# Bias rows as full-height products: ones against quadrant selectors

## The chip, the cores and the metric

The kernel runs on the 8 cores of one Trainium2 chip. Each core works on its own 4 of the 32 batches, with a copy of all weights, and no core talks to another. The metric is the device time of the slowest core, in microseconds; the median of the runs counts. TensorE (PE) multiplies, VectorE (DVE), ScalarE (ACT) and GpSimd (POOL) work on elements, and SyncE (SP) starts the transfers.

## The reference

Three layers follow each other on x (32 batches, 64 tokens, 512 features), each as x plus a function of the normalised x:

- a cross-attention over a context of 512 rows of 256 features, with query, key and value projections that have biases: `q = x Wq + bq`, `k = ctx Wk + bk`, `v = ctx Wv + bv`, softmax of `q k^T`, times v;
- a linear attention of 16 heads with `Q = ln(x Wq + bq)`, `K = ln(x Wk + bk)`, `V = ln(x Wv + bv)`, `phi_Q = tanh(Q Wfq + bfq) + 1`, `phi_K = tanh(K Wfk + bfk) + 1`, a probe softmax over the keys, and an MLP `gelu(a W1 + b1) W2 + b2` with 2048 hidden features;
- a mixture of 8 experts, whose gates are made doubly stochastic by 8 Sinkhorn rounds and whose rows are chosen by top-k per expert.

Six of the bias vectors are the matter here: `bv` of the cross-attention ("x_bv"), and `bq`, `bk`, `bv`, `bfk` and `b2` of the second layer. Each is 512 long, lies along the columns of its product, and is to be added to all rows of two tiles of 128 tokens.

## The kernel before

A core has 256 token rows, as two tiles t = 0, 1 of 128. Weights stream in as units of 128x1024 float32 (512 KB): SyncE loads one into `stage`, ScalarE rounds it to the high half in `ring` (L544), and GpSimd or VectorE subtracts that to get the low half (L405). A product of float32 accuracy is then three products of halves: `moving` (L1161) has the weights as the moving operand, 128x512 at a time, and `stationary` (L1140) as the stationary one. Every engine runs its own list in the order in which it is written out by hand, and semaphores tie the lists together; no scheduler moves anything.

The biases for `moving` products are added on TensorE by `add_bias` (L1150), as one more product into the same PSUM bank. The host puts each bias twice, into rows 0 and 1 of a quadrant of 32 partitions: biases 0 to 3 (x_bv, bq, bk, bv) into quadrants 0 to 3 of the first 512 columns, biases 4 and 5 (bfk, b2) into quadrants 0 and 1 of the second. ScalarE (L603) scales all 128 rows by `bias_sign`, which is 1 in the first row of a quadrant, -1 in the second and 0 in the others, and rounds. VectorE (L823) adds the raw value in the second row, so that the second row holds what the rounding lost. All other rows hold zeros. The product is then a stationary of two rows of ones, from `ones_r`, times the two rows of the bias. `ones_r` is a copy by ScalarE (L597) of the constant `ones`, after a wait for the constants (`in_const`).

There are twelve such products: two of x_bv (one for each tile) in the cross-attention, and two each of bq, bk, bv, bfk and b2. Around them TensorE's list has, in this order: transposes of the probabilities (L1115), the probabilities times the context (L1249, half the columns of the array), transposes of the attended rows, values (L1161 from `oT`), the projections to queries, keys and values (L1161 from `xT`), their transposes, the probe's logits (L1297, a quarter of the columns), the features (L1140 from `qT`, L1161 from `kT`), keys by values (L1329), by queries (L1341), the first products of the MLP (L1352), and then the MLP.

GpSimd's list in the first 45 us: two inverse roots for the first norm (L472, L474), the low halves of units 0, 2, 3 and 4 (L405), the inverse root of tile 0's second norm, units 5 and 6, and the inverse root of tile 1. The softmax of the cross-attention goes over VectorE (L799 to L801, the largest score and the exponent's shift `abias`) to ScalarE (L577, the exponential).

Of the kernel before, what the change touches and what calls it, by code (L numbers as in the profile page):

```python
# [6 lines left out]
B, NQ, D = 32, 64, 512  # L7
BC = B // CORES
NK, KD = 512, 256
H, DH = 16, 32  # L10
MLP = 2048
E, SLOTS = 8, 8
P = 128
# [58 lines left out]
QUADS = 4  # L72
# [51 lines left out]
def build(nc, d, out):  # L124
    fp32 = mybir.dt.float32
    f32r = mybir.dt.float32r
    bf16 = mybir.dt.bfloat16
    u32 = mybir.dt.uint32
    ALU = mybir.AluOpType
# [6 lines left out]
    with ctx:  # L136
        def sb(name, shape, dt=fp32):
            return ctx.enter_context(nc.sbuf_tensor(name, shape, dt))

        def sem(name):  # L140
            return ctx.enter_context(nc.semaphore(name))
# [3 lines left out]
        c = {n: cst[:, a:b] for n, (a, b) in CONST_COLS.items()}  # L145
# [7 lines left out]
        xn = sb("xn", [P, T, D])  # L153
        bias_raw = xn[:, :, :].rearrange("p t f -> p (t f)")
        bias = sb("bias", [P, 2 * D], f32r)
        ones_r = sb("ones_r", [P, P], f32r)
        idle = sb("idle", [P, 512], bf16)
        probs = sb("probs", [P, T, NK])
        pT = sb("pT", [P, T, KC, P])
# [21 lines left out]
        at = [0]  # L181
# [132 lines left out]
        def tile_cols(t):  # L314
# [4 lines left out]
        in_ident, in_const, in_cols, in_rows, in_bias = (  # L319
            sem(n) for n in ("in_ident", "in_const", "in_cols", "in_rows", "in_bias"))  # L320
# [10 lines left out]
        dve_chain, pool_chain = sem("dve_chain"), sem("pool_chain")  # L331
        zeroed, idle_ready = sem("zeroed"), sem("idle_ready")
        bias_high, bias_ready, vec_high, vec_pairs = (sem(n) for n in ("bias_high", "bias_ready", "vec_high", "vec_pairs"))
        gs_mm, raw_mm, raw_ready, mean_ready = (sem(n) for n in ("gs_mm", "raw_mm", "raw_ready", "mean_ready"))
        xn_added, res_ready = [sem(f"xn_added{t}") for t in range(T)], sem("res_ready")
        xT_mm, xT_hi, xT_lo = sem("xT_mm"), sem("xT_hi"), sem("xT_lo")
# [123 lines left out]
        @block.gpsimd  # L460
        def _(pool):
            count = [0]

            def edge(ins):

                ins.then_inc(pool_chain, 1)
                count[0] += 1
                return count[0]

            def rsqrt(n, t):  # L470
                pool.wait_ge(mv_ready[n], t + 1)
                v = edge(pool.tensor_scalar(var_eps[n][:, t:t + 1], mv[n][:, t, 1:2], LN_EPS, None, ALU.add))  # L472
                pool.wait_ge(pool_chain, v)
                pool.tensor_tensor(rstd[n][:, t:t + 1], var_eps[n][:, t:t + 1], minus_half[:, :], ALU.pow)\  # L474
                    .then_inc(rstd_ready[n], 1)

            done = [0]

            def lows(upto):
                for u in split_upto(upto)[done[0]:]:  # L480
                    if u in POOL_UNITS:
                        low(pool, u).then_inc(lo_pool, 1)
                done[0] = len(split_upto(upto))

            def add_norm(t):

                pool.wait_ge(norm_ready["x1"], t + 1)
                pool.tensor_tensor(res[:, t, :], res[:, t, :], xn[:, t, :], ALU.add).then_inc(xn_added[t], 1)

            v = edge(pool.memset(minus_half[:, :], -0.5))  # L490
            pool.memset(pm[:, :, :, :], 0.0).then_inc(zeroed, 1)
            pool.wait_ge(pool_chain, v)
            for t in range(T):
                rsqrt("x", t)
            lows(4)
            rsqrt("x1", 0)
            lows(6)
            rsqrt("x1", 1)
            pool.wait_ge(pv_mm, T)
            pool.memset(sv[:, :, :, P:KVW], 1.0).then_inc(ones_set, 1)  # L500

            def residual(t):

                pool.wait_ge(norm_ready["o"], t + 1)
                pool.wait_ge(xn_added[t], 1)
                pool.tensor_tensor(res[:, t, :], res[:, t, :], on[:, t, :], ALU.add).then_inc(res_ready, 1)

            rsqrt("q", 0)
            lows(8)
            rsqrt("k", 0)  # L510
            lows(9)
            rsqrt("q", 1)
            lows(12)
            rsqrt("k", 1)
            lows(10)
            rsqrt("v", 0)
            lows(11)
            rsqrt("v", 1)
            add_norm(1)
            lows(U_W1[3])  # L520
            lows(U_W1[3] + 1)
            rsqrt("o", 0)
            lows(U_W1[3] + 3)
            rsqrt("o", 1)
            residual(0)
            residual(1)
            pool.wait_ge(unit_mm, finished(U_W1[EARLY - 1]))
            pool.memset(won, 0.0).then_inc(won_zeroed, 1)
            lows(U_EXP - 1)
            for t in range(T):  # L530
                rsqrt("y", t)

        @block.scalar
        def _(act):
# [58 lines left out]

            highs(3)
            cross_probs(0)
            act.wait_ge(in_const, 16)
            act.copy(ones_r[:, :], c["ones"])  # L597
            probs_copy(0)
            cross_probs(1)

            act.wait_ge(in_bias, 16 * QUADS)
            for i in range(2):
                act.activation(bias[:, i * D:(i + 1) * D], bias_raw[:, i * D:(i + 1) * D], ACT.Copy, scale=c["bias_sign"])\  # L603
# [501 lines left out]
        def _(pe):  # L1105
# [39 lines left out]
            def add_bias(out_, n, first=True):  # L1145

                i = BIASES.index(n)
                at, q = i // QUADS * D, i % QUADS * DH
                pe.wait_ge(bias_ready, i // QUADS + 1)
                pe.matmul(out_, ones_r[q:q + 2, :], bias[q:q + 2, at:at + D], start=first, stop=False)  # L1150

            def moving(u, out_, x, first=False, last=True, between=lambda k: None, ready=lambda l: None):

# [472 lines left out]
```

## Time and profile before

| | us |
|---|---|
| timed runs | 172.1, 174.17, 174.48 |
| median of them | 174.17 |
| the profiled execution, whole | 173.0 |
| its span on the slowest core (core 2) | 171.2 |
| spans of the other cores | 168.8 to 170.7 |
| TensorE busy, of the span | 160.5 (94%) |
| VectorE, ScalarE, GpSimd busy | 107.4, 68.9, 60.7 |
| the twelve bias products (L1150), busy | 5.5 |

The profile is of one execution, on the slowest core. Times in a row are from the start of the span. A row of the timeline gives the start, the length, the engine, the line and the operation, the output and the inputs, then rows by columns of the operands; idle time before it and what ended it stands in brackets. The ends of TensorE's products are modelled and overlap with the next one, so the distance of two starts tells what a product holds the engine for. The granted clock of TensorE was 1.00 in all cores but core 2, where its mean was 0.985, with the lower level in the first 20 us.

### The profile page before, as it was taken

To read this page: it belongs to the slowest core of one execution; us is meant where nothing else is said; L and a number is where in the kernel's file an instruction comes from. 1 tells how busy PE (TensorE), PEld (TensorE's weight loads), DVE (VectorE), ACT (ScalarE), POOL (GpSimd) and SP (SyncE) were. 2 spreads that over 40 slices of the span, in tenths; PEclk is the share of its full clock that TensorE was granted. 3 is DMA by queue.
4 is the path that set the end of the run, shared out by engine and by line. 5 is a ranking of instruction groups with operands and counts; after the bars stand their busy time and mean duration, and the time that the engine had idled before them with its cause. 6 is when DMAs were issued, how large, how long until landed. Compare 5 with 4: busy or idle time off the path is not lost.

```text
span 171.2 us, 2734 instructions; the slowest of 8 cores (168.8 to 171.2 us)
## 1 busy us (share of the span) xinstructions
PE 160.5 (94%) x1039; PEld 126.0 (74%) x1039; DVE 107.4 (63%) x245; ACT 68.9 (40%) x128; POOL 60.7 (35%) x57
## 2 busy tenths in 40 slices
PE   7959998989999999997899999999999999998992
PEld 2549963547778789974788989998888867876471
DVE  1549215456699998738375866689755527567952
ACT  2082236843534661851907864386501122000130
POOL 1456041199379793937282160550001010000000
PEclk9996999999999999999999999999999999999998
DMA  5899999999999966062320347489996000000003
GB/s 135 253 351 273 362 342 339 355 325 298 345 360 331 319 213 209 6 152 93 126 97 28 126 131 239 146 300 290 279 357 225 0 4 0 0 0 0 4 0 123
DMA packets 8380, 32.24 MB, mean 188 GB/s; under 512 B 1064, under 2 KB 1448, under 8 KB 7856
## 3 DMA queue, kind: packets, MB, share of 16 engines
q1 hardware_dynamic: 8368, 32.07, 57.9%
q8 instruction: 8, 0.13, 0.3%
q14 instruction: 4, 0.03, 0.1%
HBM read 31.54 MB, written 0.52 MB: 187 GB/s over the span
## 4 chain that ended last, share of the span: by engine, by line
PE 84%; DMA 4%; DVE 4%; ACT 3%; issue 1%; SPq 1%; POOL 0%; DVEq 0%; ACTq 0%
PE banks L1161 38%; PE banks L1140 18%; PE banks L1352 7%; PE banks L1115 5%; DMA stage<-in_weights 4%; PE banks L1504 2%; PE banks L1150 2%; PE banks L1249 2%; PE banks L1525 1%; PE banks L1341 1%; PE banks L1490 1%; PE banks L1236 1%; PE banks L1419 1%; PE banks L1221 1%; ACT xn L655 1%
## 5 line engine op out<-in xcount | busy, mean ns | idle before, releaser
L405 POOL TENSOR_TENSOR ring<-stage,ring 128x1024 fp32r<-128x1024 f32 x18 | 44.1, 2451 | 34.2 <-ACT ring L544 34.2
L544 ACT CAST ring<-stage 128x1024 fp32r<-128x1024 f32 x31 | 31.7, 1058 | 10.7 <-DMA stage<-in_weights 10.7
L1161 PE MATMUL banks<-ring,xT 128*128 128x512 f32 x120 | 31.0, 402 | 0.0
L1161 PEld LDWEIGHTS banks<-ring,xT 128*128 128x128 f32 x120 | 21.5, 188 | 4.7 <-issue 0.5
L1140 PE MATMUL banks<-xT,ring 128*128 128x256 f32 x168 | 22.7, 296 | 1.9 <-ACT xT L551 1.9
L1140 PEld LDWEIGHTS banks<-xT,ring 128*128 128x128 f32 x168 | 22.3, 204 | 3.0 <-ACT ring L544 2.7
L1161 PE MATMUL banks<-ring,gT 128*128 128x512 f32 x96 | 23.6, 394 | 0.0
L1161 PEld LDWEIGHTS banks<-ring,gT 128*128 128x128 f32 x96 | 17.5, 188 | 3.3
L405 DVE TENSOR_TENSOR ring<-stage,ring 128x1024 fp32r<-128x1024 f32 x13 | 17.2, 1344 | 0.8 <-ACT ring L544 0.7
L687 ACT ACTIVATE area<-banks,cols 128x256 f32<-128x256 f32 x16 | 6.7, 473 | 12.1 <-PE banks L1140 10.8
L769 DVE TENSOR_TENSOR xT<-banks,xT 128x256 fp32r<-128x256 f32 x16 | 5.9, 419 | 8.0 <-ACT xT L551 7.8
L1140 PE MATMUL banks<-qT,ring 128*128 128x256 f32 x72 | 9.4, 286 | 0.0
L1140 PEld LDWEIGHTS banks<-qT,ring 128*128 128x128 f32 x72 | 8.8, 191 | 0.2 <-issue 0.2
L994 DVE CAST gT<-area 128x512 fp32r<-128x512 f32 x8 | 4.2, 527 | 6.2 <-ACT area L687 6.2
L551 ACT CAST xT<-banks 128x256 fp32r<-128x256 f32 x16 | 5.1, 382 | 6.9 <-PE banks L1115 6.9
L472 POOL TENSOR_SCALAR var_eps_y<-mv_y 128x1 f32<-128x1 f32 x2 | 0.4, 223 | 20.3 <-DVE mv_y L743 20.3
L712 ACT COPY area<-banks 128x320 f32<-128x320 f32 x2 | 0.9, 427 | 14.7 <-PE banks L1490 14.7
L1161 PE MATMUL banks<-ring,kT 128*128 128x512 f32 x24 | 6.3, 406 | 0.0
L1111 PE MATMUL banks<-idle 128*128 128x512 bf16 x12 | 4.6, 548 | 1.2 <-DVE idle L776 1.2
L995 DVE TENSOR_TENSOR gT<-area,gT 128x512 fp32r<-128x512 f32 x8 | 5.5, 693 | 0.3
L1150 PE MATMUL banks<-bias,ones_r 2*128 2x512 f32 x12 | 5.5, 496 | 0.0
L1161 PEld LDWEIGHTS banks<-ring,kT 128*128 128x128 f32 x24 | 4.3, 188 | 1.4 <-issue 0.7
(204 smaller groups left out, 251.0 us busy)
## 6 DMA issues: line engine op xcount, KB each, us to landing
stage<-in_weights SPq DMA_DIRECT2D x38, 512.0 KB, 10.7
area<-in_ctxT SPq DMA_DIRECT2D x1, 2048.0 KB, 16.2
area<-in_ctx SPq DMA_DIRECT2D x2, 1024.0 KB, 19.0
rows<-in_rows SPq DMA_DIRECT2D x1, 2048.0 KB, 29.0
rows<-in_weights SPq DMA_DIRECT2D x4, 512.0 KB, 8.9
area<-in_weights SPq DMA_DIRECT2D x2, 512.0 KB, 11.8
res<-in_x SPq DMA_DIRECT2D x2, 256.0 KB, 3.2
probs<-in_weights SPq DMA_DIRECT2D x1, 512.0 KB, 11.8
```

The source lines that it names most:

```text
L405: return eng.tensor_tensor(half(u, 1), stage[:, in_stage(u), :], half(u, 0).bitcast(fp32), ALU.subtract)
L544: act.copy(half(u, 0), stage[:, in_stage(u), :]).then_inc(hi_split, 1)
L551: act.copy(dst[:, 0, 2 * i:2 * i + 2, tile_cols(t)], split(bank(bk), DC)[:, 2 * i:2 * i + 2, :])\
L687: ins = act.activation(g32[:, u % 2, o, :], bank(H1_BANKS[u % 4])[:, o * TOK:(o + 1) * TOK], ACT.Gelu, bias=b1c[:, f:f + 1])
L769: dve.tensor_tensor(dst[:, 1, 2 * i:2 * i + 2, tile_cols(t)], split(bank(bk), DC)[:, 2 * i:2 * i + 2, :], dst[:, 0, 2 * i:2 * i + 2, tile_ ...
L995: dve.tensor_tensor(gT[:, u % G_SLOTS, 1], g32[:, u % 2], gT[:, u % G_SLOTS, 0].bitcast(fp32), ALU.subtract)\
L1111: pe.matmul(bank(bk), idle[:, 0:P], idle[:, :], start=True, stop=True)
L1115: ins = pe.transpose(bank(bk)[:, k * P:(k + 1) * P], in_(k), ident)
L1140: ins = pe.matmul(outs[o], half(u, w)[:, at:at + P], x[:, l, k, :], start=(done[o] == 0), stop=(done[o] == len(PARTS) * DC - 1))
L1150: pe.matmul(out_, ones_r[q:q + 2, :], bias[q:q + 2, at:at + D], start=first, stop=False)
L1161: ins = pe.matmul(out_, x(l, k), half(u, w)[:, k * D:(k + 1) * D], start=(first and k == 0 and n == 0), stop=(last and k == 1 and n == len ...
L1352: ins = pe.matmul(bank(H1_BANKS[u])[:, o * TOK + t * P:o * TOK + (t + 1) * P], native(U_W1[u])[:, at:at + P], raw_T[:, t, k, :], start=(k ...
```

## The change

The two rows of ones are gone. In their place stand four stationaries `quad_of[:, q, :]` of 128x128, each with ones in the 32 rows of quadrant q and zeros elsewhere. `add_bias` multiplies all 128 rows of the bias tile by the selector of its quadrant; the rows that aren't the bias's are zero in one factor or the other. GpSimd makes the selectors from two constants after its third low half, with a wait for the constants of its own, and TensorE waits for the one that it uses. ScalarE no longer copies the ones; its wait for the constants stands after the second exponential.

```diff
-        ones_r = sb("ones_r", [P, P], f32r)
+        quad_of = sb("quad_of", [P, QUADS, P], f32r)
...
+            def quads():
+
+                pool.wait_ge(in_const, 16)
+                for q in range(QUADS):
+                    pool.tensor_scalar(quad_of[:, q, :], c["ones"], c["block_mask"][:, P + q:P + q + 1], None, ALU.mult)\
+                        .then_inc(quads_ready, 1)
+
...
             for t in range(T):
                 rsqrt("x", t)
+            lows(3)
+            quads()
             lows(4)
             rsqrt("x1", 0)
...
             cross_probs(0)
-            act.wait_ge(in_const, 16)
-            act.copy(ones_r[:, :], c["ones"])
             probs_copy(0)
             cross_probs(1)
 
+            act.wait_ge(in_const, 16)
             act.wait_ge(in_bias, 16 * QUADS)
...
                 i = BIASES.index(n)
-                at, q = i // QUADS * D, i % QUADS * DH
+                at, q = i // QUADS * D, i % QUADS
                 pe.wait_ge(bias_ready, i // QUADS + 1)
-                pe.matmul(out_, ones_r[q:q + 2, :], bias[q:q + 2, at:at + D], start=first, stop=False)
+                pe.wait_ge(quads_ready, q + 1)
+                pe.matmul(out_, quad_of[:, q, :], bias[:, at:at + D], start=first, stop=False)
```

GpSimd's list before, from the first norm to unit 5 and 6 (`ring<-stage,ring` is a low half, the rest inverse roots):

```order
L474 TENSOR_TENSOR rstd_x<-var_eps_x,minus_half 128x1 [waits pool_chain]
L405 TENSOR_TENSOR ring<-stage,ring 128x1024 [waits hi_split] x4
L472 TENSOR_SCALAR var_eps_x1<-mv_x1 128x1 [waits mv_ready_x1]
L474 TENSOR_TENSOR rstd_x1<-var_eps_x1,minus_half 128x1 [waits pool_chain]
L405 TENSOR_TENSOR ring<-stage,ring 128x1024 [waits hi_split] x2
```

The same place of the changed kernel:

```order
L475 TENSOR_TENSOR rstd_x<-var_eps_x,minus_half 128x1 [waits pool_chain]
L406 TENSOR_TENSOR ring<-stage,ring 128x1024 [waits hi_split] x3
L490 TENSOR_SCALAR quad_of<-cst 128x128 [waits in_const]
L490 TENSOR_SCALAR quad_of<-cst 128x128 x3
L406 TENSOR_TENSOR ring<-stage,ring 128x1024 [waits hi_split]
L473 TENSOR_SCALAR var_eps_x1<-mv_x1 128x1 [waits mv_ready_x1]
L475 TENSOR_TENSOR rstd_x1<-var_eps_x1,minus_half 128x1 [waits pool_chain]
```

The four selectors stand between the third and the fourth low half, so unit 4's low half and the second norm's inverse root are queued behind them. On TensorE the list is the same, product by product, but for the stationary of the twelve.

## Rows read from the trace of the kernel before

**Rows 1.** The page: its first line, and the chain that ended last, by line.
```profile
span 171.2 us, 2734 instructions; the slowest of 8 cores (168.8 to 171.2 us)
...
PE banks L1161 38%; PE banks L1140 18%; PE banks L1352 7%; PE banks L1115 5%; DMA stage<-in_weights 4%; PE banks L1504 2%; PE banks L1150 2%; PE banks L1249 2%; PE banks L1525 1%; PE banks L1341 1%; PE banks L1490 1%; PE banks L1236 1%; PE banks L1419 1%; PE banks L1221 1%; ACT xn L655 1%
```

**Rows 2.** Chain of waits in order of time: start, us, what.
```profile
26.34 0.17 DVE abias L801
...
58.02 0.43 PE banks L1150
...
99.20 2.75 PE banks L1161 x12
```

**Rows 3.** The page's groups, line L1150: busy, mean ns, idle before.
```profile
L1150 PE MATMUL banks<-bias,ones_r 2*128 2x512 f32 x12 | 5.5, 496 | 0.0
```

**Rows 4.** TensorE's timeline, 30 to 38 us: start, us, engine, line, operation.
```profile
30.70 0.66 PE L1115 MATMUL banks<-cst,probs 128*128 128x128 f32 x4
31.28 0.50 PE L1150 MATMUL banks<-bias,ones_r 2*128 2x512 f32 x1
31.71 0.44 PE L1115 MATMUL banks<-cst,aT 128*128 128x128 f32 x2
...
32.50 1.08 PE L1249 MATMUL banks<-area,pT 128*64 128x256 f32 x8
...
37.98 0.66 PE L1115 MATMUL banks<-cst,xn 128*128 128x128 f32 x4 [0.36 <-DVE xn L747]
```

**Rows 5.** TensorE's timeline, 40 to 55 us.
```profile
40.38 3.01 PE L1161 MATMUL banks<-ring,xT 128*128 128x512 f32 x12
43.32 0.50 PE L1150 MATMUL banks<-bias,ones_r 2*128 2x512 f32 x1
43.76 1.66 PE L1161 MATMUL banks<-ring,xT 128*128 128x512 f32 x6
...
49.82 0.60 PE L1115 MATMUL banks<-cst,area 128*128 128x128 f32 x4
50.35 0.49 PE L1150 MATMUL banks<-bias,ones_r 2*128 2x512 f32 x1
50.77 3.04 PE L1161 MATMUL banks<-ring,xT 128*128 128x512 f32 x12
53.65 0.60 PE L1115 MATMUL banks<-cst,area 128*128 128x128 f32 x4
54.00 3.00 PE L1161 MATMUL banks<-ring,xT 128*128 128x512 f32 x12
```

**Rows 6.** ScalarE's timeline, at 31 and at 74 us.
```profile
31.39 0.59 ACT L582 COPY pT<-banks 128x512 f32<-128x512 f32 x1
...
73.52 0.60 ACT L641 ACTIVATE area<-banks 128x512 f32<-128x512 f32 x1
```

**Rows 7.** TensorE's timeline at 74 us, and its weight loads at 89 us.
```profile
74.31 1.12 PE L1341 MATMUL banks<-area 128*64 128x132 f32 x16
...
89.25 0.42 PEld L1115 LDWEIGHTS banks<-cst,area 128*128 128x128 f32 x4 [0.25 <-DVE area L762]
```

**Rows 8.** GpSimd's timeline, 23 to 37 us, and its group of 128x512 additions.
```profile
23.95 2.35 POOL L405 TENSOR_TENSOR ring<-stage,ring 128x1024 fp32r<-128x1024 f32 x1 [8.06 <-ACT ring L544]
33.59 2.39 POOL L405 TENSOR_TENSOR ring<-stage,ring 128x1024 fp32r<-128x1024 f32 x1 [7.29 <-ACT ring L544]
36.21 0.22 POOL L472 TENSOR_SCALAR var_eps_x<-mv_x 128x1 f32<-128x1 f32 x1 [0.23 <-DVE mv_x L743]
...
L488 POOL TENSOR_TENSOR res<-res,xn 128x512 f32<-128x512 f32 x1 | 1.3, 1274 | 0.0
```

**Rows 9.** SyncE's queue: issue of the constants' transfer, and its time to landing.
```profile
6.64 0.63 SPq L436 DMA_DIRECT2D cst<-in_consts  x1
...
DMA to landing us min/median/max: 19.7/19.7/19.7
```

**Rows 10.** VectorE's timeline at 25 us.
```profile
25.84 0.47 DVE L800 TENSOR_TENSOR amax<-amax,s 128x1 f32<-128x1 f32 x1
```

More of the change, by code:

```diff
@@ L333, in build @@
         bias_high, bias_ready, vec_high, vec_pairs = (sem(n) for n in ("bias_high", "bias_ready", "vec_high", "vec_pairs"))
+        quads_ready = sem("quads_ready")
         gs_mm, raw_mm, raw_ready, mean_ready = (sem(n) for n in ("gs_mm", "raw_mm", "raw_ready", "mean_ready"))
```

## The prediction

> **What bounds the kernel now.** I read the page first, then the chain of waits, then TensorE's timeline around the twelve bias products, then what stands beside them on ScalarE, GpSimd and VectorE. The chain is TensorE almost everywhere: the bias line (L1150) has 2.0% of it, 3.4 us of the 171.2 us span [rows 1]. So the products of this line are themselves work that the end waits for, and the question is what one costs beside what a full-height product costs.
>
> The yardstick is the MLP part of the chain, where nothing waits: 12 products of 128x512 with a 128-row stationary take 2.75 us, 0.229 us each [rows 2]. The bias product has the same 512 columns, and is listed with 2 rows and 496 ns, twelve times [rows 3]. Ends on TensorE are modelled, so I use start to start. In the stream at 40 us, twelve ordinary products run from 40.38 to the bias product at 43.32, 2.94 us instead of 2.75, and the bias product holds the engine to 43.76, 0.44 us instead of 0.23 [rows 5]. So it pays about 0.2 us on entry and 0.2 us on exit. The second sample agrees: four transposes to a bias product take 50.35 - 49.82 = 0.53 us, the same four to an ordinary product 54.00 - 53.65 = 0.35 us; the exit is 50.77 - 50.35 = 0.42 us [rows 5]. Columns and kind of operand are those of its neighbours, only the height differs, so I put the excess of about 0.40 us to the change of height on the way in and out.
>
> **What the change removes: the excess of the two-row products.** I go through the twelve in order and ask each time whether TensorE or another engine ends the step.
>
> Products 1 and 2 (x_bv, at 31.28 and shortly after). Entry 31.28 - 30.70 = 0.58 against 0.35, exit 31.71 - 31.28 = 0.43 against 0.23 [rows 4, 5]: 0.43 us. The second leaves into half-width products, which I count as a change of shape that stays, so only its entry goes: 0.18 us as at 50 us. Together 0.61 us. But the next product, at 32.50 [rows 4], reads what ScalarE copies at 31.39 for 0.59 us, ready at 31.98 [rows 6]: at most 0.52 us, less 0.04 of hand-over, 0.48 us. Then the chain goes over VectorE's statistics to GpSimd's step at 36.21, which sat idle for only 0.23 us behind its own subtraction begun at 33.59 [rows 8]. That subtraction is released by ScalarE, whose work stands behind the copy at 31.39 that does not move, and will come somewhat earlier too. Between 0.23 and 0.48 I take **0.40**, nearer to the upper end because both release it.
>
> Products 3, 4 and 5 (bq, bk, bv of the first tile). TensorE is idle for 0.36 us before the transposes at 37.98 and waits there for VectorE's normalised x [rows 4]: **0**. The cover is that wait; were it gone, they would give up to 3 x 0.4 us.
>
> Products 6, 7 and 8 (bq, bv, bk of the second tile). All three stand in the full stream: two of 0.19 + 0.21 = 0.40 (the second at 43.32, the first alike), and one of 0.18 + 0.19 = 0.37 [rows 5]: **1.17**.
>
> Product 9 (bfk, first tile, at 58.02 on the chain) follows the 32-column products of the logits, so its entry is a change of shape either way; its exit 0.43 falls to 0.23 [rows 2]: **0.20**.
>
> Product 10 (bfk, second tile). Three products later stands the step at 74.31 [rows 7], which needs the query features that ScalarE ends at 73.52 + 0.60 = 74.12 [rows 6]. So 0.19 us less the hand-over can be had, whatever the product saves: **0.15**.
>
> Products 11 and 12 (b2). The weights of the transposes behind product 11 were held 0.25 us for VectorE's norm and start at 89.25 [rows 7]; product 12 stands before a wait for ScalarE's copy, with those transposes as its release. Neither ends anything: **0**.
>
> What is late next after these: VectorE, at 32 and 89 us, and ScalarE at 74 us; behind the last place TensorE runs alone to the end, so what is gained by 75 us reaches the end.
>
> **What it adds.** GpSimd makes four selectors, 128x128 each, behind its third subtraction, begun at 23.95 for 2.35 us, that is from 26.30 on, and behind the landing of the constants, 6.64 + 19.7 = 26.34 us [rows 8, 9]. No such instruction is in the trace. Below it is bounded by 0.22 us, what the 128x1 step takes at 36.21, above by 1.27 us, the 128x512 addition [rows 8]. Between 512 columns (1.27) and 1024 (2.39) lie 2.2 ns for a column, which makes 0.14 + 0.28 = 0.42 us for 128. I take 0.42, because it is the only estimate with the right width: four take 1.7 us and end at about 28.0. Queued behind them is the subtraction that did not start before 33.59 [rows 8], so it is not held until one selector costs (33.59 - 26.34) / 4 = 1.8 us, above the upper bound. The first selector is wanted by TensorE from 31.05, five selectors' time later; the others from 36 us.
>
> **The port.** VectorE's 128x1 step at 25.84 took 0.47 us and its like at 26.34 took 0.16 us [rows 10, 2]; the first ended at 26.31, as GpSimd's subtraction ended at 26.30 [rows 8]. So the small steps of VectorE with two SBUF inputs wait for a running GpSimd instruction. The next one, at 26.34, is on the chain [rows 2], and the first selector can start at the same moment. If it goes first, 0.42 us are lost, if not, none: I charge **0.20**. The Trainium skill says so too ("SBUF — State Buffer", section "SBUF: two separate sides"): the pair of ports that the two engines share is an exclusive lock for the whole instruction, and the loser is blocked. By that rule all four in a row could hold VectorE, which is my slower rival below.
>
> **ScalarE** loses its copy of the ones (one instruction) and its wait for the constants goes behind the second exponential. It stood idle after it for TensorE's transposes, so this gives nothing. The selectors' product loads 128 rows of weights instead of two; the load is in the yardstick already.
>
> **Sum.** 0.40 + 1.17 + 0.20 + 0.15 - 0.20 = 1.72 us, 1.0%. The profiled execution took 173.0 us and would take 171.3. The three timed runs (172.1, 174.17, 174.48) lie around it; the middle of all four executions is 173.6, and 173.6 - 1.7 = **171.9 us**.
>
> **Rivals.**
>
> *The excess isn't the height's.* If a two-row product costs what a full one does and the excess comes from something that stays (a new stationary, the bias tile), nothing changes: 173.6 us. Against it is that ordinary products too change their stationary each time and take 0.229 us. The Trainium skill stands on this side ("TensorE: Matmul & The Clock Gate", section "Why this matters for your kernels"): a single product over 32 rows takes the same time as one over 128. By it the sum would be 0. Chance 0.12.
>
> *The selectors hold VectorE (slower).* Place: the step at 26.34, on the chain. Price: four selectors back to back with no gap for VectorE. At 0.42 us each 1.7 us are lost and 173.4 is left; at the upper bound of 1.27 us, 5.1 us, 173.6 - 1.9 + 5.1 = 176.8. It decides from 1.92 / 4 = 0.48 us a selector. For it speaks the coincidence of 26.30, 26.34 and 26.34; against it that VectorE's step of 25.84 got in at once when the subtraction ended, so a gap between two selectors may be enough. Chance 0.09.
>
> *The gain is swallowed later.* The weights, splits and norms that TensorE meets between 45 and 75 us had slack that the chain doesn't show; if one of them is a microsecond late, half of the gain goes: about 172.9. The chain has DMA at the start only. Chance 0.09.
>
> *All twelve count.* If the waits that I name move with TensorE, 12 x 0.40 = 4.8 us: 168.8 us. Against it are the 0.36 and 0.25 us waits for VectorE. Chance 0.05.
>
> **How the numbers follow.** The forecast, a gain between 1.2 and 2.6 us, has the remaining 0.65, and alone the range 170.9 to 172.5. The executions of one kernel differ by 2.4 us here, which the range has to take in. It reaches down to 170.0, leaving out most of the last rival, and up to 174.2, leaving out the slower rival above break-even. A measurement can tell about 2% (3.5 us) from no change. Faster by more than that needs the last rival or a lucky median: 0.09. Slower by more needs selectors near their upper bound: 0.03. The rest, 0.88, is within 2%.
>
> **What would show it.** In the changed kernel's timeline the bias product should be listed with 128 rows, and hold TensorE about 0.23 us from start to start in the stream at 40 us, with twelve products before it in 2.75 us; if it still takes 0.4, the first rival is right. The stretch from the transposes of the first probabilities to the transposes of the second tile's queries should shrink by about 1.8 us. The four selectors should take 0.4 us each and end before 29 us; a VectorE step of 0.5 us or more at 26 us shows the lock. At 74 us the half-width products should now wait for ScalarE, and at 89 us the transposes for VectorE. I am wrong if these waits grow to eat the gain, or if the stream at 40 us keeps its gaps.

## The result, and the profile after

The changed kernel takes 172.41 us (median of 20 runs, 170.87 to 189.36), the kernel before 174.06 us (median of 20 runs beside them). The ratio, over the runs in which neither die was disturbed, is 0.9913 with a 95% interval of 0.9884 to 0.9941: 0.9% faster, or 1.5 us. The interval leaves out 1, so the gain is real, and it is within the 2% that count as the same. The forecast was 171.9 us, in a range of 170.0 to 174.2, with a gain of 1.72 us.

The profiled execution took 174.5 us. Its cores 0 and 1 have spans of 172.6 and 172.7 us at a granted clock of 0.98, the other six 166.8 to 168.9 us at 1.00. I read core 5, whose clock was 1.00 before and after (span 168.9, then 168.1 us). TensorE's timeline on core 5 of the changed kernel, as in [rows 4, 5] (start, us, engine, line, operation):

```profile
29.20 0.66 PE L1124 MATMUL banks<-cst,probs 128*128 128x128 f32 x4
29.61 0.48 PE L1160 MATMUL banks<-bias,quad_of 128*128 128x512 f32 x1
29.93 0.38 PE L1124 MATMUL banks<-cst,aT 128*128 128x128 f32 x2
...
36.12 0.66 PE L1124 MATMUL banks<-cst,xn 128*128 128x128 f32 x4 [0.33 <-DVE xn L756]
36.54 1.63 PE L1171 MATMUL banks<-ring,oT 128*128 128x512 f32 x6
38.01 0.39 PE L1160 MATMUL banks<-bias,quad_of 128*128 128x512 f32 x1
38.23 2.88 PE L1171 MATMUL banks<-ring,xT 128*128 128x512 f32 x12
40.95 0.39 PE L1160 MATMUL banks<-bias,quad_of 128*128 128x512 f32 x1
41.18 1.53 PE L1171 MATMUL banks<-ring,xT 128*128 128x512 f32 x6
42.55 0.60 PE L1124 MATMUL banks<-cst,xn 128*128 128x128 f32 x4
```

The bias product has 128 rows now. In the stream it holds TensorE from 38.01 to 38.23 and from 40.95 to 41.18, 0.22 and 0.23 us, and the twelve products between take 38.23 to 40.95 = 2.72 us, where [rows 5] had 2.94 and 0.44.

To put all cores and kernels side by side I cut TensorE's path into segments, start to start. It goes from the transposes of the first tile's probabilities (24.97 us before and 25.88 us after on core 5; those at 29.20 above are the second tile's) to the MLP's first product of L1149 from `xT` (L1140 before; 93.86 and 93.00 us). Core 5, except where the changed kernel is marked otherwise:

| segment of TensorE's list | bias products in it | before | after | change | forecast |
|---|---|---|---|---|---|
| first probabilities to first values (L1161 from `oT`) | 1, 2 | 6.14 | 5.76 | -0.38 | -0.40 |
| to the first `xn` transposes | 3 to 5 | 4.47 | 4.48 | 0 | 0 |
| to the second `xn` transposes | 6, 7 | 7.27 | 6.43 | -0.84 | -0.80 |
| to the queries' transposes | none | 4.74 | 4.90 (4.61 to 5.87 on cores 2 to 7) | +0.16 | 0 |
| to the next transposes | 8 | 3.82 | 3.43 | -0.39 | -0.37 |
| to the third | none | 3.21 | 3.21 | 0 | 0 |
| to the fourth | 9 | 4.39 | 4.20 | -0.19 | -0.20 |
| to the first token scores (L1315, before L1305) | none | 3.21 | 3.21 | 0 | 0 |
| to the second token scores | none | 8.05 | 8.05 | 0 | 0 |
| to the MLP's first L1149 product | 10 to 12 | 23.59 | 23.45 | -0.14 | -0.15 |
| all | | 68.89 | 67.12 | -1.77 | -1.92 |

The forecast's column is without the 0.20 us for the port. The segments with bias products give 1.94 us; all eight cores repeat them within 0.04 us, apart from those with a lowered clock. The span of core 5 fell by 0.8 us only, because its path began 0.91 us later. Where the path begins differs from core to core and between executions: 24.97 to 27.37 us in the first profile before, 24.50 to 25.89 us here, 24.5 to 28.8 us over all profiles. The table leaves that out.

GpSimd and VectorE around the selectors, core 5:

```profile
22.45 2.35 POOL L406 TENSOR_TENSOR ring<-stage,ring 128x1024 fp32r<-128x1024 f32 x1 [6.60 <-ACT ring L554]
25.26 2.38 POOL L490 TENSOR_SCALAR quad_of<-cst 128x128 fp32r<-128x128 f32 x4 [0.46 <-DMA cst<-in_consts]
31.78 2.39 POOL L406 TENSOR_TENSOR ring<-stage,ring 128x1024 fp32r<-128x1024 f32 x1 [4.14 <-ACT ring L554]
```
```profile
24.35 0.47 DVE L809 TENSOR_TENSOR amax<-amax,s 128x1 f32<-128x1 f32 x1
24.85 0.16 DVE L810 TENSOR_TENSOR abias<-s,amax 128x1 f32<-128x1 f32 x1
...
25.99 0.25 DVE L809 TENSOR_TENSOR amax<-amax,s 128x1 f32<-128x1 f32 x1
26.28 0.16 DVE L810 TENSOR_TENSOR abias<-s,amax 128x1 f32<-128x1 f32 x1
```

Four selectors take 2.38 us, 0.595 each, and end at 27.6; the next subtraction starts 4.14 us later, released by ScalarE. VectorE's step that takes 0.47 us is held by the subtraction, which ends at 24.80, as in [rows 10, 8]. Beside the selectors the same kinds of steps take 0.25 and 0.16 us here.

The waits that were to end products 10 and 11, on core 5 (the third row is from TensorE's weight loads):

```profile
70.59 0.60 ACT L650 ACTIVATE area<-banks 128x512 f32<-128x512 f32 x1
```
```profile
71.25 1.12 PE L1351 MATMUL banks<-area 128*64 128x132 f32 x16
```
```profile
86.17 0.42 PEld L1124 LDWEIGHTS banks<-cst,area 128*128 128x128 f32 x4 [0.44 <-DVE area L771]
```

The half-width products start 0.06 us after ScalarE's copy ends (71.19). The weights behind product 11 wait 0.44 us for VectorE, where [rows 7] had 0.25: the product's gain has gone into this wait.

What was not in the sum is in the fourth segment. ScalarE and TensorE on core 7 of the changed kernel:

```profile
42.42 1.05 ACT L554 CAST ring<-stage 128x1024 fp32r<-128x1024 f32 x1 [5.39 <-DMA stage<-in_weights]
43.37 0.64 ACT L561 CAST xT<-banks 128x256 fp32r<-128x256 f32 x2
```
```profile
41.18 0.60 PE L1124 MATMUL banks<-cst,xn 128*128 128x128 f32 x4
41.53 1.63 PE L1171 MATMUL banks<-ring,xT 128*128 128x512 f32 x6
43.88 3.29 PE L1171 MATMUL banks<-ring,xT 128*128 128x512 f32 x12 [0.72 <-ACT xT L561]
```

ScalarE's list has the rounding of weight unit 8 ahead of the copy `xT` of the second tile. The unit lands at 42.42, TensorE's transposes for that copy began at 41.18, and so the copy comes at 43.37 and TensorE waits. On cores 0 and 1 the same happens with unit 6 ahead of the copy `aT`, and more follows. Core 0, first ScalarE, then TensorE, then two stretches with the busy time of each engine, the granted clock, the DMA share and GB/s:

```profile
36.55 1.04 ACT L554 CAST ring<-stage 128x1024 fp32r<-128x1024 f32 x1 [4.30 <-DMA stage<-in_weights]
37.50 0.47 ACT L598 ACTIVATE aT<-banks,rl 128x256 f32<-128x256 f32 x1
```
```profile
38.02 0.69 PE L1124 MATMUL banks<-cst,aT 128*128 128x128 f32 x2 [3.87 <-ACT aT L598]
...
40.06 2.90 PE L1171 MATMUL banks<-ring,oT 128*128 128x512 f32 x6
```
```profile
30.00:40.00 10.00, 6.10 (x31) 3.97 (x32) 3.63 (x7) 3.94 (x6) 7.81 (x5) 0.80 1.02 327
40.00:50.00 10.00, 10.00 (x42) 8.19 (x42) 6.22 (x13) 4.24 (x7) 2.58 (x7) 0.86 0.99 336
```

After 3.87 us without work the granted clock is down, and six products take 2.90 us instead of the 1.63 of core 5. These two cores are the slowest of the execution.

### The profile page after: what moved, and what is told of

The parts are those of the page before. It is cut to its first block, busy times and chain, and to the rows that moved or that the text cites. A ratio compares the mean times of both kernels' runs of the same rounds, so it can differ in the third digit from the quotient of the medians.

```text
span 172.7 us, 2747 instructions; the slowest of 8 cores (166.8 to 172.7 us)
## 1 busy us (share of the span) xinstructions
PE 159.3 (92%) x1039; PEld 126.9 (73%) x1039; DVE 107.4 (62%) x245; ACT 68.8 (40%) x127; POOL 62.7 (36%) x61
## 4 chain that ended last, share of the span: by engine, by line
PE 73%; DMA 14%; DVE 4%; ACT 3%; issue 2%; SPq 2%; POOL 0%; DVEq 0%; ACTq 0%; POOLq 0%
PE banks L1171 37%; DMA stage<-in_weights 14%; PE banks L1149 12%; PE banks L1124 5%; PE banks L1362 4%; PE banks L1120 2%; PE banks L1514 2%; PE banks L1213 1%; PE banks L1535 1%; PE banks L1351 1%; PE banks L1160 1%; PE banks L1500 1%; PE banks L1429 1%; DVE area L771 1%; SPq L440 1%
## 5 line engine op out<-in xcount | busy, mean ns | idle before, releaser
L1171 PEld LDWEIGHTS banks<-ring,xT 128*128 128x128 f32 x120 | 22.1, 192 | 4.2
L1171 PE MATMUL banks<-ring,gT 128*128 128x512 f32 x96 | 23.6, 394 | 0.0
L1149 PE MATMUL banks<-xT,ring 128*128 128x256 f32 x168 | 21.2, 284 | 2.0 <-ACT xT L561 2.0
L1149 PEld LDWEIGHTS banks<-xT,ring 128*128 128x128 f32 x168 | 20.8, 191 | 3.1 <-ACT ring L554 2.8
L1149 PE MATMUL banks<-qT,ring 128*128 128x256 f32 x72 | 9.4, 286 | 0.0
L1149 PEld LDWEIGHTS banks<-qT,ring 128*128 128x128 f32 x72 | 8.8, 191 | 0.2 <-issue 0.2
L1160 PE MATMUL banks<-bias,quad_of 128*128 128x512 f32 x12 | 6.1, 524 | 0.0
L1124 PE MATMUL banks<-cst,area 128*128 128x128 f32 x32 | 5.0, 279 | 0.5 <-DVE area L756 0.3
```

What stands on the lines that cost most here:

```text
L1124: ins = pe.transpose(bank(bk)[:, k * P:(k + 1) * P], in_(k), ident)
L1149: ins = pe.matmul(outs[o], half(u, w)[:, at:at + P], x[:, l, k, :], start=(done[o] == 0), stop=(done[o] == len(PARTS) * DC - 1))
L1160: pe.matmul(out_, quad_of[:, q, :], bias[:, at:at + D], start=first, stop=False)
L1171: ins = pe.matmul(out_, x(l, k), half(u, w)[:, k * D:(k + 1) * D], start=(first and k == 0 and n == 0), stop=(last and k == 1 and n == len ...
```

## Experiments

### Is it the height?

**e1_two_rows** takes the changed kernel, with selectors, waits and GpSimd's list, and multiplies two rows of them.

```diff
-                pe.matmul(out_, quad_of[:, q, :], bias[:, at:at + D], start=first, stop=False)
+                two = slice(q * DH, q * DH + 2)
+                pe.matmul(out_, quad_of[two, q, :], bias[two, at:at + D], start=first, stop=False)
```

> The changed kernel with one thing undone: add_bias takes only the first two rows of the quadrant from the selector and from the bias tile, so the products have two rows again, while GpSimd still makes the selectors. Height theory: the whole gain goes. In the stream a bias product again holds TensorE 0.42 to 0.44 us from start to start with 0.2 us lost ahead of it, and the stretch from the first transposes of the probabilities to the first MLP product (68.9 us before, 67.1 us in the changed kernel, both on core 5) is 68.9 +- 0.2 us. Rival (the excess belonged to the ones made by ScalarE or to ScalarE's copy): it stays at 67.1 us.

This run and the next three are single executions, beside 174.50 us of the kernel before. This one took 177.28 us. The segments with bias products are those of the kernel before again: 6.14, 7.27, 3.82, 4.40, 23.6 us. TensorE on core 5:

```profile
38.69 3.01 PE L1172 MATMUL banks<-ring,xT 128*128 128x512 f32 x12
41.63 0.50 PE L1161 MATMUL banks<-bias,quad_of 2*128 2x512 f32 x1
42.05 1.66 PE L1172 MATMUL banks<-ring,xT 128*128 128x512 f32 x6
```

2.94 us for the twelve, 0.42 for the bias product. In these segments the whole gain is the height's. The whole path was expected at 68.9 us and took 69.0 to 75.1, through waits for late weights: core 3 waited until 37.61 us for unit 6 (from the first values to the `xn` transposes 8.95 instead of 4.48 us) and ran on at a lowered clock.

TensorE's weight loads show what goes with the excess. Core 5 before, then after, around product 7 (whose own rows begin at 40.93 and at 40.95):

```profile
40.93 0.18 PEld L1150 LDWEIGHTS banks<-bias,ones_r 2*128 2x128 f32 x1 [0.35 <-issue]
41.36 1.23 PEld L1161 LDWEIGHTS banks<-ring,xT 128*128 128x128 f32 x6 [0.25 <-issue]
```
```profile
40.73 0.19 PEld L1160 LDWEIGHTS banks<-bias,quad_of 128*128 128x128 f32 x1
40.96 1.32 PEld L1171 LDWEIGHTS banks<-ring,xT 128*128 128x128 f32 x6
```

At one height the load (0.19 us) starts 0.22 us ahead of its product, beside the one before. With two rows it starts only with its product, and so does the load of the full product behind. Two loads of about 0.2 us that overlap with nothing are about the excess; that they are all of it is read from the rows and was not tested by itself.

**e2_thrice** adds the bias of products 7 and 8 three times with two rows each; it computes with three times these biases.

```diff
+                for n_ in range(times):
+                    pe.matmul(out_, quad_of[two, q, :], bias[two, at:at + D], start=first and n_ == 0, stop=False)
```

> As the two-row kernel, but the bias product of bv and that of bk of the second tile are issued three times in a row (the bias is then added three times, so the output is not the reference's). Height theory, cost at each change: the four extra two-row products take 0.23 us each from start to start, and only the last one of a group 0.43 us. Rival, cost of each two-row product: 0.43 us for every one, the group of three 1.3 us instead of 0.9 us.

174.94 us. Two more two-row products in a row cost 7.70 to 7.76 - 7.27 = 0.43 to 0.49 us in the stream and 4.29 - 3.82 = 0.47 in the segment of product 8: about 0.235 each, the price of a full product (0.229 in [rows 2]). The excess of 0.4 us is paid once for the group, at the change of height. Core 5:

```profile
41.48 0.96 PE L1162 MATMUL banks<-bias,quad_of 2*128 2x512 f32 x3
42.37 1.69 PE L1173 MATMUL banks<-ring,xT 128*128 128x512 f32 x6
```

**e3_rows64** gives the products the 64 rows of a half in place of 128.

```diff
+                half_ = slice(q // 2 * 2 * DH, (q // 2 + 1) * 2 * DH)
+                pe.matmul(out_, quad_of[half_, q, :], bias[half_, at:at + D], start=first, stop=False)
```

> The bias product over 64 rows (two quadrants, lower or upper half of the selector and of the bias tile). Height theory, any change of height costs: 0.43 us for the product and 0.2 us ahead of it, the stretch 68.9 us as with two rows. Rival, only a very short product costs: 0.23 us and 67.1 us.

174.63 us, and segments of 6.15, 7.28, 3.84 and 4.39 us, as with two rows. Of the three heights tried, half the array costs as much as two rows, and only the neighbours' own height is free. Core 5:

```profile
40.42 3.04 PE L1172 MATMUL banks<-ring,xT 128*128 128x512 f32 x12
43.38 0.49 PE L1161 MATMUL banks<-bias,quad_of 64*128 64x512 f32 x1
43.80 1.66 PE L1172 MATMUL banks<-ring,xT 128*128 128x512 f32 x6
```

### Which of the twelve count?

**e4_five_two_rows** returns the five products that the forecast put at zero (3, 4, 5, 11, 12) to two rows.

```diff
+                if n == "b2" or (n in ("bq", "bk", "bv") and calls[n] == 1):
+                    two = slice(q * DH, q * DH + 2)
+                    pe.matmul(out_, quad_of[two, q, :], bias[two, at:at + D], start=first, stop=False)
```

(Here `calls` counts the products of a bias in TensorE's list, whose first one of bq, bk and bv belongs to the first tile.)

> Full height at seven places, two rows again at the five to which the sum gave 0: bq, bk, bv of the first tile and both b2. If those are off the chain, the stretch stays at 67.1 us +- 0.1. Rival, all twelve count: up to 5 x 0.4 = 2 us come back, of the b2 products alone 0.4 to 0.8 us.

173.17 us. Core 0, which met no late weights, has 66.80 us from end to end, as the best core of the changed kernel (66.81, core 4), with 5.76, 4.48, 6.44, 4.56, 3.44, 3.21, 4.20, 3.21, 8.05, 23.45. The five give nothing. The other cores have 67.2 to 69.8 us in all, through waits for units 6 and 8. Their product segments are the same but for one: on cores 2, 5 and 7, where unit 6 made the `xn` transposes 0.4 to 1.4 us late, the segment of products 6 and 7 took 8.02 to 8.05 us instead of 6.43. On core 2 the granted clock was 0.50 from 37 to 40 us.

### What hides part of the gain, and does the order of ScalarE's list give it back?

**e5_scalar_order** moves ScalarE's copies ahead of the roundings of units that may not have landed.

```diff
-            highs(6)
+            highs(5)
             attended_copy(1)
             attended_high(1)
+            highs(6)
             norm_high("x1", 0)
-            highs(8)
+            highs(7)
             norm_high("x1", 1)
             highs(9)
```

> The changed kernel with ScalarE's list in another order: the split of unit 6 stands behind both copies of the attended rows of the second tile, and the split of unit 8 behind the split of the second norm, in place of ahead of them. Theory, the gain is partly swallowed where ScalarE waits in its queue for a weight transfer: the two stretches of TensorE in which cores of the changed kernel differ (values to x1 transposes 4.48 to 8.32 us, x1 transposes to query transposes 4.54 to 5.87 us) are 4.5 and 4.55 us on every core, the whole stretch 66.8 to 66.9 us on all eight, and the time falls by 1 to 3 us against the changed kernel, ratio to the kernel before 0.975 to 0.985. Rival (what is late is a low half by GpSimd or the transfer for its own product): the excess stays on the same cores, ratio 0.99.

**e6_before_order** makes the same edit in the kernel before.

> The kernel before, two-row products and no selectors, with the same new order of ScalarE's list. Theory: the stretch is 68.7 to 68.8 us on every core, and the ratio to the kernel before 0.985 to 0.998, since there the late transfers hit less often. Against the changed kernel with this order, the difference is then the full 1.9 us (1.1%) of the products. Rival (the difference between the two kernels comes from the waits and not from the products): both have the same time in this order.

Both waits are gone on all eight cores of both: 4.48 and 4.55 to 4.58 us. ScalarE on core 3 of e5, where the copy stands first now and it waits for TensorE instead:

```profile
42.86 0.65 ACT L561 CAST xT<-banks 128x256 fp32r<-128x256 f32 x2 [4.77 <-PE banks L1125]
43.40 1.06 ACT L554 CAST ring<-stage 128x1024 fp32r<-128x1024 f32 x1
44.63 1.05 ACT L554 CAST ring<-stage 128x1024 fp32r<-128x1024 f32 x1 [0.17 <-DMA stage<-in_weights]
```

With the order the same on both sides and no waits, the path is 68.71 to 68.74 us before and 66.77 to 66.80 after on cores 4 to 6: 1.94 us, all of the products' gain. But the time did not follow. e5 is at 173.75 us (median of 6; 175.27 for the kernel before on that chip, a quotient of medians of 0.991), where I had expected a ratio of 0.975 to 0.985; e6 is at 174.84 us, ratio 0.996 (0.9912 to 1.0008). Between the medians of e6 and e5 lie 1.1 us, not the 1.9 expected. In e5 another loss stood in the waits' place: cores 0 to 3 of the profiled execution took 67.93 to 68.09 us, since the segments from the queries' transposes to the fourth ones took 3.75 to 3.94, 3.68 and 4.5 to 4.7 us. TensorE was not idle there and its clock was lower (0.81 on core 3 from 50 to 55 us); on the other die it fell at 120 us. Core 3, then core 5:

```profile
40.00:60.00 20.00, 20.00 (x107) 16.34 (x106) 17.35 (x38) 9.82 (x20) 14.95 (x17) 0.92 1.00 337
...
120.00:140.00 20.00, 19.75 (x106) 16.38 (x105) 10.12 (x23) 4.81 (x9) 1.56 (x4) 0.96 0.41 139
```
```profile
40.00:60.00 20.00, 20.00 (x112) 16.31 (x111) 17.32 (x35) 9.64 (x20) 15.34 (x16) 1.00 0.99 338
...
120.00:140.00 20.00, 19.75 (x98) 16.55 (x98) 9.57 (x20) 3.87 (x7) 1.56 (x4) 0.86 0.46 160
```

The later one is not e5's: core 5 of e6 has a clock of 0.86 from 120 to 140 us too, and cores 4 to 7 take 76.9 to 77.1 us behind the path in both, against 75.1 to 75.2 in the changed kernel's first profile.

**e9_changed_again** and **e10_scalar_order_again** time the changed kernel and the one of e5 side by side on another chip.

> The changed kernel as it is, timed on one chip beside the next one. The stretch from the first probabilities' transposes to the first MLP product should be 66.8 us on the cores where no late weight transfer holds ScalarE's list, and 67.2 to 68.2 on the others. If this scatter reaches the time, its ratio to the kernel before is about 0.991 and that of the next run lower by 0.3 to 0.6 points; if what the list costs is given back elsewhere (a lowered clock where all cores run in step), the two ratios are equal within their intervals.

> The changed kernel with ScalarE's copies ahead of the roundings of the late weights, as in e5. The stalls ahead of x0 and q0 should be gone again on all eight cores (4.5 us each). If the order alone helped, its ratio is 0.3 to 0.6 points below that of the changed kernel on this chip; if the clock falls on one die as in e5, the ratios are equal and the segment q0 to k1 is long on the cores of that die.

e9: 173.57 us (171.66 to 187.63), ratio 0.9865 (0.9803 to 0.9927). e10: 172.35 us (171.74 to 173.36), ratio 0.988 (0.9829 to 0.9932). The ratios can't be told apart. In e10 the path is 66.77 to 66.90 us on seven cores (67.69 on core 4), in e9 66.77 to 72.26. e9's core 7 shows how far a unit can be late:

```profile
46.56 1.04 ACT L554 CAST ring<-stage 128x1024 fp32r<-128x1024 f32 x1 [7.22 <-DMA stage<-in_weights]
```

So the order makes this stretch nearly even; a gain of it in the median (1.2 us here, none in e5) is not shown.

The starts of the path explain a part of that. In the 24 cores of the changed kernel's three profiles, 16 of the 18 whose path starts before 26.7 us wait for unit 6 or 8, and one of the 6 that start later. The kernel's time is that of its slowest core, and in the profiles of e5, e10 and e12 (below) this is a core that starts at 27.6 to 28.0 us and waits for neither. There a wait taken from the others shortens nothing.

**e11_before_again** and **e12_changed_third** ask whether the late weights come with the change.

> The kernel before as it is, for a second profile of it. Open is whether the waits for late weights ahead of q0 (and x0) come with the change. If they are scatter of the transfers that any execution has, some of the eight cores should show a segment x1 to q0 above 4.7 us or v0 to x0 above 4.6 us, by 0.3 to 2 us, as in the run with two rows of the selectors. If they come with the change (TensorE earlier, or GpSimd's list), all cores stay at 4.55 to 4.75 and 4.47 to 4.53 as in the first profile. The segments with bias products repeat either way: 6.14, 7.26, 3.82, 4.40 us.

> The changed kernel as it is, right behind the one before on the same chip. The product segments should be 5.76, 6.43, 3.43 and 4.20 us on cores at the full clock. If the late weights are scatter, it has about as many cores with a wait ahead of q0 or x0 as the run of the kernel before; if they come with the change, it has several (5 to 7 of 8, as in its first two profiles) where the kernel before has one or none.

e11 took 174.54 us; the product segments are 6.14, 7.26, 3.82, 4.39. Two of its eight cores wait ahead of `xn` (0.08 and 0.53 us beyond 4.48) and none ahead of the queries. e12 took 171.86 us in the profiled execution, and five of its eight cores wait ahead of the queries, by 0.2 to 0.9 us. (Another execution of it took 187.63 us, and one of the kernel before beside it 178.76.) Over all profiles, 2 cores of 16 before lose over 0.1 us in these two segments, and 17 of 24 after. A reason can be read from ScalarE. Core 0 of e11:

```profile
44.16 1.05 ACT L544 CAST ring<-stage 128x1024 fp32r<-128x1024 f32 x1 [4.93 <-DMA stage<-in_weights]
45.11 0.64 ACT L551 CAST xT<-banks 128x256 fp32r<-128x256 f32 x2
```

Its TensorE began the transposes for that copy at 44.19, 0.03 us after the unit had landed. In the 16 cores of the kernel before, unit 8's rounding begins from 2.8 us before these transposes to 0.13 us behind, in 14 of the 16 from 0.03 to 1.3 us before. The changed TensorE is 1.22 us earlier there (0.38 + 0.84), while the transfers are not: unit 8's rounding begins at 41.8 to 44.4 us before and at 41.5 to 43.6 us on cores 2 to 7 after. The segment then grows by just what the unit is behind the transposes: 42.42 - 41.18 = 1.24 us on core 7, whose segment is 5.83 instead of 4.57; 1.30 us on core 2 (5.87). The speed of TensorE alone does not make them, though. e1, e2 and e3 have its old speed, with the selectors in GpSimd's list, and over 0.1 us is lost on 13 of their 24 cores: on all eight of e1, one of e2 and four of e3. On six of e1's cores unit 8 landed 0.3 to 1.8 us behind the transposes. The landing itself differs by about a microsecond between executions, and why it was so late in e1 is not settled. How many of the 17 come from the 1.2 us is therefore open, and so is a part of the selectors in it.

### The selectors' price and the port

**e8_sixteen_selectors** makes twelve more selectors into a scratch tile behind the four.

```diff
+                for n in range(3):
+                    for q in range(QUADS):
+                        v = edge(pool.tensor_scalar(scratch[:, q, :], c["ones"], c["block_mask"][:, P + q:P + q + 1], None, ALU.mult))
+                    pool.wait_ge(pool_chain, v)
```

> The changed kernel with twelve further selectors, written to a scratch tile behind the four. At the 0.6 us each of the changed kernel's trace GpSimd is busy with them from about 25.3 to 34.9 us, past the 31.8 at which unit 4's low half could start. Theory (deciding point at 1.8 us a selector, 7.2 us in all): that low half and the inverse root of the second norm behind it come 3 us later, and the stretch from values to x1 transposes grows from 4.5 to about 7.4 us. VectorE's step with two SBUF inputs at 28.5 us waits at most one selector, 0.6 us. Rival (VectorE is locked out by the whole row): the bias tile is ready several us late, and the first bias product with it.

179.01 us (median of 3). GpSimd on core 5:

```profile
25.42 2.38 POOL L491 TENSOR_SCALAR quad_of<-cst 128x128 fp32r<-128x128 f32 x4
27.78 7.60 POOL L495 TENSOR_SCALAR scratch<-cst 128x128 fp32r<-128x128 f32 x12
35.47 2.35 POOL L407 TENSOR_TENSOR ring<-stage,ring 128x1024 fp32r<-128x1024 f32 x1
37.79 0.22 POOL L474 TENSOR_SCALAR var_eps_x<-mv_x 128x1 f32<-128x1 f32 x1
```

Sixteen in a row last until 35.38 and push the subtraction, and behind it the norm's root, to 37.79: TensorE then waits 3.26 us for `xn`, and the segment of products 3 to 5 takes 7.31 to 8.47 us instead of 4.48. So the queue behind the selectors is the danger, as the forecast's point of 1.8 us a selector said: four at 0.6 leave 4 us idle behind them, sixteen do not. VectorE's small steps beside these selectors took 0.15 to 0.31 us, and its two 128x512 steps at 29 and 31.6 us 0.86 and 0.84 instead of 0.75, so sixteen back to back do not hold VectorE as one subtraction does.

**e7_order_one_stream** is e5 with VectorE's two small steps written so that they read one tensor and a per-row scalar.

```diff
-                after(edge(dve.tensor_tensor(amax[:, t, 1:2], amax[:, t, 0:1], s0[:, t:t + 1], ALU.add)))
-                dve.tensor_tensor(abias[:, t:t + 1], s0[:, t:t + 1], amax[:, t, 1:2], ALU.subtract)\
+                after(edge(dve.tensor_scalar(amax[:, t, 1:2], amax[:, t, 0:1], s0[:, t:t + 1], None, ALU.add)))
+                dve.tensor_scalar(abias[:, t:t + 1], amax[:, t, 1:2], s0[:, t:t + 1], -1.0, ALU.subtract, ALU.mult)\
```

> The changed kernel with ScalarE's new order and with VectorE's two 128x1 steps of each softmax tile written with a scalar operand, so that they read one SBUF stream and a scalar instead of two streams. Port theory: the step that took 0.47 us while GpSimd's low half ran takes 0.16 us, 0.3 us less on the chain, and the ratio is 0.002 lower than with the order alone. Rival (it is the completion of the step before, or any SBUF read of VectorE): it stays 0.47 us and the time the same.

173.23 us, ratio 0.9905 (0.9871 to 0.994). Core 3, while GpSimd's subtraction ran from 23.08 to 25.43:

```profile
24.97 0.21 DVE L810 TENSOR_SCALAR amax<-amax,s 128x1 f32<-128x1 f32 x1
25.22 0.21 DVE L811 TENSOR_SCALAR abias<-amax,s 128x1 f32<-128x1 f32 x1
```

The first step takes 0.21 us on all eight cores, instead of 0.47 (0.98 on core 7 of e9): in this form VectorE does not wait for GpSimd. The second takes 0.21 instead of 0.16. The steps belong to the first tile, whose probabilities TensorE waits for. From its first product of the scores to the first probabilities' transposes it takes 4.10 to 4.11 us on all eight cores, and 4.30 to 4.46 in e5: 0.19 us and more are gained on the path, ahead of the table's segments. The expected 0.3 was too much, and the ratio can't show so little. On core 0 the `xn` transposes were late all the same (5.31 instead of 4.48 us): unit 4's low half on GpSimd ran until 34.92 us, with the norm's root queued behind it. The new order of ScalarE's list does not cover that.

## Why the prediction was right, and where it was not

**The excess is the height's: right.** The first rival (nothing changes) is dead by e1, and e2 and e3 say more than I had: the price is for a change of height, not for a low product, and 64 rows pay it too. The Trainium skill ("TensorE: Matmul & The Clock Gate", section "Why this matters for your kernels") has a single product over 32 rows take the time of one over 128. Between products of its own height that holds here (0.235 us in e2); between full ones a two-row product costs 0.4 us more, and there the measurement decides.

**Where the excess lies: one term's split was off, its sum not.** I charged 0.19 us on the way in and 0.21 while the bias product held the engine. In the stream the twelve products *between* two bias products carried both an exit and an entry: the six products behind the second one took 45.25 - 43.76 = 1.49 us on core 2 before, against 42.55 - 41.18 = 1.37 now. For product 8, too, the hold falls only from 0.42 to 0.32 us, and the twelve behind it from 2.88 to 2.75. Counting entry, hold and what follows gives the same 0.4 us.

**Products 1 and 2: 0.40 forecast, 0.38 measured.** **6 to 8: 1.17 against 1.23** (0.84 and 0.39). **9: 0.20 against 0.19. 10: 0.15 against 0.14**, ended by ScalarE as named. **3, 4, 5, 11, 12: zero**, by the table and by e4; VectorE's `xn` and `area` are what is waited for there. One figure of the prediction, the 1.8 us under "What would show it", does not follow from these terms: the stretch to the second tile's queries was to shrink by about 1.8 us, where 0.40 + 1.17 make 1.57; it shrank by 1.61 us on core 4 and 1.45 on core 5.

**The selectors: 0.42 us forecast, 0.595 measured**, inside the bounds of 0.22 and 1.27. The error is the straight line through 512 and 1024 columns of another operation. It cost nothing, since GpSimd had 4.14 us to spare.

**The port: 0.20 us forecast; 0.15 on 2 of 24 cores and nothing on the other 22.** This is the term of the sum that failed. VectorE does wait for a subtraction of GpSimd (0.47 us), as the Trainium skill has it ("SBUF — State Buffer", section "SBUF: two separate sides": the shared port pair is locked for a whole instruction, against a VectorE step with two SBUF inputs; e7's steps with one tensor input took 0.21 us beside it). But the first selector rarely met the step on the chain. It began 0.2 to 0.8 us after GpSimd was free on the cores of the first profile, held by the constants, mostly beside the second tile's steps, which took 0.16 to 0.25 us. On cores 3 and 5 of e12 it began as the subtraction ended, the case that the prediction feared: the chain's step took 0.31 us instead of 0.16, and the first probabilities' transposes came 0.15 us later. The larger price is the subtraction's, and both kernels pay it: its step took up to 0.98 us on e9 and 1.11 us on core 1 of e11. The slower rival fails by its mechanism: at 0.595 us a selector its point of 0.48 was passed, yet VectorE waited at most for a part of one. A step with two SBUF inputs even took its 0.16 us inside a running selector (at 25.40 us on core 0 of the changed kernel, the selector from 25.02 to 25.64). So for the selectors the lock over a whole instruction is not what was measured, and the measurement decides.

**"The gain is swallowed later": its mechanism happened, at half its price.** The slack that "the chain doesn't show" was ScalarE's, at 43 us, 0.03 to 1.3 us on 14 of 16 cores. I had looked at engines' idle time around each product, and not at what ScalarE's list does while TensorE is busy. The products' path gained 1.94 us, the medians 174.06 - 172.41 = 1.65, and the ratio stands for 1.5 us. The difference fits these waits, the lowered clock of single cores and the start of the path, which lies 1.4 to 3.8 us apart on the cores of one execution and decides in some which core is slowest; the shares are not shown, since e5 and e10 took the waits away and the ratio stayed. That the port was charged too much and the waits nothing kept the sum of 1.72 near the result, and that part is luck.

## What to carry to other kernels

A product of 512 columns with 2 or 64 rows among products of 128 costs about 0.4 us more than one of their height, so in a stream of full products fill it up with zeros, and group the low ones where they can't be filled. Count a shorter step only where TensorE itself ends the segment, and write down for each other engine's list how late its next item may come: here a gain of 1.2 us met a slack of 0.03 to 1.3 us that no chain of waits showed. In an in-order list, put a copy that TensorE waits for ahead of work on data that may still be in flight, for it took these waits out of that stretch, but time it before counting on it: a wait on a core that is not the slowest costs nothing. When cores are compared, look first at where the stretch begins on each.

## What was not expected of the hardware

- 64 rows next to 128 cost as much as 2 rows (7.28 against 7.27 us for the segment of products 6 and 7; 6.43 with 128).
- Before, the two products bk and bv of the first tile read rows of different quadrants and ran side by side: two in 0.50 us. At full height the pair takes 0.71. The gain per product is then smaller, which the wait behind them hid.
- A wait of TensorE often left the core at a lowered clock afterwards: 0.86 from 40 to 50 us on core 0 of the changed kernel (six products in 2.90 us for 1.63), and 0.50 from 48 to 50 us on core 7 of e9, whose twelve products behind a wait of 2.55 us took 4.17 us for about 2.75. A short one was enough in the kernel before: core 6 of e11, the slowest of its execution, reached the `xn` transposes 0.53 us late and took 8.89 us for the next segment instead of 7.26. But not always: core 1 of e3 waited 1.86 us for `aT` and its granted clock stayed at 1.00.
- Cores of one die lost clock together with TensorE busy (0.92 on core 3 of e5 from 40 to 60 us, 0.86 on core 5 from 120 to 140, the latter in e6 too). What sets it off stays open; it is as large as the gain sought here.
